# A state product in three f32r passes at the end of the slot, and gates that leave PSUM through silu

### What does this kernel compute?

```python
proj = hidden_states @ in_proj_w.T
gate, xBC, dt = jnp.split(proj, [INTER, INTER + CONV_DIM], axis=-1)
...
xBC = jax.nn.silu(jnp.swapaxes(conv, 1, 2))
...
scores = jnp.einsum('bclhn,bcshn->bchls', Cc, Bc) * Lmat
Ydiag = jnp.einsum('bchls,bcshp->bclhp', scores, xdt)
decay_states = jnp.exp(cs[..., -1:] - cs)
states = jnp.einsum('bclhn,bchl,bclhp->bchpn', Bc, decay_states, xdt)
...
    new = carry * cd[:, :, None, None] + st
...
Yoff = jnp.einsum('bclhn,bchpn,bchl->bclhp', Cc, prev, jnp.exp(cs))
Y = (Ydiag + Yoff).reshape(Bsz, S, H, P) + x * D[None, None, :, None]
...
yg = y * jax.nn.silu(gate)
yg_g = yg.reshape(Bsz, S, NG, GROUP)
rstd = jax.lax.rsqrt(jnp.mean(jnp.square(yg_g), axis=-1, keepdims=True) + EPS)
out = (yg_g * rstd).reshape(Bsz, S, INTER) * norm_w
return out @ out_proj_w.T
```

### What was edited?

The state product becomes three f32r products (high x high, high x low, low x high), and moves behind the output projection, to the end of the slot. VectorE splits the transposed B as it copies it from PSUM; ScalarE writes the high half of the decayed `xdt` behind `gated`, and GpSimd the low half behind `squares`. `xdtd` and its halves have one buffer each; the squares are summed in place of `ysq`, without a tile of their own; VectorE's state update stands behind `y_low`. The sum of squares is multiplied by one column of ones and not 128. The five late gates leave PSUM by ScalarE with silu, and the silu at the end of slot 7 covers the other three.

```diff
-        ident, tri, ones, a_col = (const[:, 0:P], const[:, P:2 * P], const[:, 2 * P:3 * P],
-                                   const[:, 3 * P:3 * P + 1])
+        ident, tri, one, a_col = (const[:, 0:P], const[:, P:2 * P], const[:, 2 * P:2 * P + 1],
+                                  const[:, 2 * P + 1:2 * P + 2])
...
-        scores_ps, btok_ps, sq_ps = misc_ps[:, 0:P], misc_ps[:, P:2 * P], xT_ps[:, 0:P]
+        scores_ps, btok_ps, sq_ps = misc_ps[:, 0:P], misc_ps[:, P:2 * P], xT_ps[:, 0:1]
...
                 last.then_inc(y_mm, 1)
+
+            def state_product(sl):
                 if leaves(sl):
-                    pe.wait_ge(xdtd_up, n_leave(sl) + 1)
-                    pe.wait_ge(btok_up, sl.s * U + sl.k // 2 + 1)
+                    pe.wait_ge(xd_lo, n_leave(sl) + 1)
+                    pe.wait_ge(b_lo, sl.s * U + sl.k // 2 + 1)
                     if sl.q0 > 0:
                         pe.wait_ge(st_up, n_leave(sl))
-                    pe.matmul(st_ps[:], btok[:, sl.k // 2 % 2], xdtd[:, r], start=True, stop=True).then_inc(st_mm, 1)
+                    c = sl.k // 2 % 2
+                    split3(st_ps[:], lambda _: bhi[:, c], lambda _: blo[:, c], lambda _: xdhi[:], lambda _: xdlo[:],
+                           1, True, True).then_inc(st_mm, 1)
...
                         if stage is out_project or sl.k % 2 == 0:
                             stage(sl.at(-1))
+                if sl.cur:
+                    state_product(sl)
...
-                    act.activation(gate[p][:, c], proj_ps[j % RING][:], ACT.Copy).then_inc(gate_raw, 1)
+                    act.activation(gate[p][:, c], proj_ps[j % RING][:],
+                                   ACT.Copy if c < RAW_GATES else ACT.Silu).then_inc(gate_up, 1)
...
             def silu_gate(sl):
                 p = 1 - sl.par
-                act.wait_ge(gate_raw, ACT_GATES * (sl.s + 2))
-                act.wait_ge(gate_raw_v, (XT - ACT_GATES) * (sl.s + 2))
-                act.activation(gate[p][:], gate[p][:], ACT.Silu).then_inc(gate_silu, 1)
+                v = gate[p][:, 0:RAW_GATES]
+                act.wait_ge(gate_up, XT * (sl.s + 1) + RAW_GATES)
+                act.activation(v, v, ACT.Silu).then_inc(gate_silu, 1)
...
+            def decayed_hi(sl):
+                act.wait_ge(xdtd_up, n_leave(sl) + 1)
+                act.wait_ge(st_mm, n_leave(sl))
+                act.activation(xdhi[:], xdtd[:], ACT.Copy).then_inc(xd_hi, 1)
...
                 if sl.prev:
                     gated(sl.at(-1))
+                if sl.cur and leaves(sl):
+                    decayed_hi(sl)
...
                 for i in range(RING):
-                    if sl.k < X_SILU_SLOT:
-                        for j in now[max(i, early):i + 1]:
-                            leave_projection(sl, j)
+                    for j in now[max(i, early):i + 1]:
+                        leave_projection(sl, j)
                     split_w(sl.at(1), then[i:i + 1])
-                    if i == 0 and sl.proj and sl.k == X_SILU_SLOT:
+                    if i == 1 and sl.proj and sl.k == X_SILU_SLOT:
                         silu_x(sl)
...
-                if sl.q0 >= 2:
-                    pool.wait_ge(st_mm, n_leave(sl) - 1 if sl.k >= 2 else LEAVE * sl.s)
-                pool.tensor_tensor(heads(xdtd[:, r]), heads(xdt[:, r]), dend[:, r].unsqueeze(2).to_broadcast([P, HH, HD]),
+                if sl.q0 > 0:
+                    pool.wait_ge(xd_lo, n_leave(sl))
+                pool.tensor_tensor(heads(xdtd[:]), heads(xdt[:, r]), dend[:, r].unsqueeze(2).to_broadcast([P, HH, HD]),
                                    ALU.mult).then_inc(xdtd_up, 1)
+
+            def decayed_lo(sl):
+                pool.wait_ge(xd_hi, n_leave(sl) + 1)
+                pool.tensor_tensor(xdlo[:], xdtd[:], xdhi[:].bitcast(F32), ALU.subtract).then_inc(xd_lo, 1)
...
                 if sl.prev:
                     squares(sl.at(-1))
+                if sl.cur and leaves(sl):
+                    decayed_lo(sl)
                 feed_forward(sl, ffn_norm_root, None, None)
                 split_w(sl.at(1))
...
-            def leave_gate(sl, tiles):
-                p = 1 - sl.par
-                for j in tiles:
-                    c = KIND_INDEX[j]
-                    dve.wait_ge(proj_mm, PT * (sl.s + 1) + j + 1)
-                    if c == ACT_GATES and sl.q0 >= 0:
-                        dve.wait_ge(y_gated, START + sl.s * SLOTS)
-                    dve.tensor_copy(gate[p][:, c], proj_ps[j % RING][:]).then_inc(gate_raw_v, 1)
...
-                if leaves(sl):
-                    update_state(sl)
                 dve.wait_ge(y_sum, sl.n() + 1)
                 dve.wait_ge(gate_silu, sl.s + 1)
+                dve.wait_ge(gate_up, XT * (sl.s + 1))
                 dve.tensor_tensor(v, v, gate[sl.par][ytile(sl)], ALU.mult).then_inc(y_gated, 1)
...
-                dve.tensor_copy(btok[:, sl.k // 2 % 2], btok_ps).then_inc(btok_up, 1)
+                c = sl.k // 2 % 2
+                dve.tensor_copy(bhi[:, c], btok_ps).then_inc(b_hi, 1)
+                dve.wait_ge(b_hi, sl.s * U + sl.k // 2 + 1)
+                dve.tensor_tensor(blo[:, c], btok_ps, bhi[:, c].bitcast(F32), ALU.subtract).then_inc(b_lo, 1)
...
                     y_low(sl.at(-1))
+                    if leaves(sl.at(-1)):
+                        update_state(sl.at(-1))
```

More of the change, by code:

```diff
@@ L44 @@
 X_SILU_SLOT = 6
-ACT_GATES = TILES[:FIRST_TILE[X_SILU_SLOT]].count("g")
+RAW_GATES = TILES[:FIRST_TILE[X_SILU_SLOT]].count("g")
 LAST_FREE = STEPS % 2
@@ L92, in build @@
         xdt = sb("xdt", [P, 2, HC])
-        xdtd = sb("xdtd", [P, 2, HC])
+        xdtd = sb("xdtd", [P, HC])
+        xdhi = sb("xdhi", [P, HC], F32R)
+        xdlo = sb("xdlo", [P, HC], F32R)
         state = sb("state", [P, 2, HC])
-        btok = sb("btok", [P, 2, P])
+        bhi = sb("bhi", [P, 2, P], F32R)
+        blo = sb("blo", [P, 2, P], F32R)
         dend = sb("dend", [P, 2, HH])
@@ L101, in build @@
         sqs = sb("sqs", [P, P])
-        sq2 = sb("sq2", [P, 2, P])
         ms, rstd = sb("ms", [P, 1]), sb("rstd", [P, 1])
         mhalf = sb("mhalf", [P, U])
-        const = sb("const", [P, 3 * P + 1])
-        ident, tri, ones, a_col = (const[:, 0:P], const[:, P:2 * P], const[:, 2 * P:3 * P],
-                                   const[:, 3 * P:3 * P + 1])
+        const = sb("const", [P, 2 * P + 2])
+        ident, tri, one, a_col = (const[:, 0:P], const[:, P:2 * P], const[:, 2 * P:2 * P + 1],
+                                  const[:, 2 * P + 1:2 * P + 2])
         dtb = sb("dtb", [P, 1])
@@ L160, in build @@
         w_hi, w_lo, proj_mm = sem("w_hi"), sem("w_lo"), sem("proj_mm")
-        gate_raw_v = sem("gate_raw_v")
-        tap0, taps, gate_raw, x_silu, gate_silu = (sem("tap0"), sem("taps"), sem("gate_raw"),
+        tap0, taps, gate_up, x_silu, gate_silu = (sem("tap0"), sem("taps"), sem("gate_up"),
                                                    sem("x_silu"), sem("gate_silu"))
@@ L168, in build @@
         o_hi, o_lo = sem("o_hi"), sem("o_lo")
-        x_tr, scores_mm, btok_up, xdt_up, xdtd_up = (sem("x_tr"), sem("scores_mm"), sem("btok_up"),
-                                                     sem("xdt_up"), sem("xdtd_up"))
+        x_tr, scores_mm, xdt_up, xdtd_up = sem("x_tr"), sem("scores_mm"), sem("xdt_up"), sem("xdtd_up")
+        b_hi, b_lo, xd_hi, xd_lo = sem("b_hi"), sem("b_lo"), sem("xd_hi"), sem("xd_lo")
         seg_masked, seg_exp, cdec_exp, dend_arg, dend_exp, cend_up, seg_up, cdec_up = (
@@ L451, in project @@
                             pe.wait_ge(taps, last_tap(step, c))
-                        elif c < ACT_GATES:
-                            pe.wait_ge(gate_raw, ACT_GATES * step + c + 1)
                         else:
-                            pe.wait_ge(gate_raw_v, (XT - ACT_GATES) * step + c - ACT_GATES + 1)
+                            pe.wait_ge(gate_up, XT * step + c + 1)
                     r = j % RING
@@ L475, in sum_squares @@
                     pe.wait_ge(xdt_up, sl.n() + 3)
-                pe.matmul(sq_ps, sqs[:], ones, start=True, stop=True).then_inc(sq_mm, 1)
+                pe.matmul(sq_ps, sqs[:], one, start=True, stop=True).then_inc(sq_mm, 1)
             def prepare(sl):
@@ L493, in prepare @@
                         pe.wait_ge(seg_up, sl.n())
-                        pe.wait_ge(btok_up, sl.s * U + u)
+                        pe.wait_ge(b_lo, sl.s * U + u)
                     pe.transpose(btok_ps, bc[p][:, 0, tok], ident)
@@ L529, in turn @@
                 if f < 2:
-                    pe.wait_ge(gate_raw_v, (XT - ACT_GATES) * STEPS)
-                    pe.wait_ge(gate_raw, ACT_GATES * STEPS)
+                    pe.wait_ge(gate_up, XT * STEPS)
                     pe.wait_ge(taps, last_tap(STEPS - 1, CONV - 1))
@@ L648, in gated @@
                 act.activation(yhi[:], v, ACT.Copy).then_inc(y_hi, 1)
-                act.wait_ge(sq_part, START + sl.n())
+                if sl.q0 > 0:
```

(26 more changed lines are left out.)

### What does the profiler show before the change?

One profiled execution on the slowest core, in us unless ns is written; L12 is line 12 of the kernel. 1 busy time (PEld: TensorE's weight loads), 2 busy tenths in 40 slices (PEclk: granted clock), 3 DMA queues, 4 the chain that ended last, 5 costly groups with the idle time before them and its releaser, 6 DMA issues.

```text
span 1688.8 us, 28719 instructions
## 1 busy us (share of the span) xinstructions
PE 1620.3 (96%) x9812; PEld 1287.1 (76%) x9812; DVE 1399.2 (83%) x2055; ACT 1165.6 (69%) x2255; POOL 1027.3 (61%) x1039
## 2 busy tenths in 40 slices
PE   5989999999999999999999999999999999999897
PEld 4767878777787877877787777878777787877676
DVE  5779697987969789795988969698896969889696
ACT  3586776767677676767667686766868676686751
POOL 2357566666756666664766657576665757666552
PEclk9999999999999999999999999999999999999999
DMA  3563233334224333424433333343333324333221
GB/s 117 149 168 102 93 121 122 119 107 134 91 100 126 121 120 107 131 91 146 132 103 125 101 118 116 100 135 103 115 111 112 122 92 142 103 113 107 84 92 37
DMA packets 104671, 191.09 MB, mean 113 GB/s; under 512 B 28496, under 2 KB 31696, under 8 KB 104016
## 3 DMA queue, kind: packets, MB, share of 16 engines
q1 hardware_dynamic: 104528, 189.26, 34.7%
HBM read 183.45 MB, written 5.77 MB: 112 GB/s over the span
## 4 chain that ended last, share of the span: by engine, by line
PE 55%; ACT 17%; DVE 16%; issue 7%; POOL 2%; DMA 1%; SPq 0%; DVEq 0%; ACTq 0%; POOLq 0%
PE proj_ps L393 28%; PE out_ps L393 13%; ACT seg L669 6%; DVE olo L1018 5%; PE y_ps L511 4%; PE y_ps L516 3%; PE st_ps L524 3%; ACT gate L642 2%; DVE seg L1061 2%; PE xT_ps L489 2%; ACT ysq L650 1%; ACT ohi L682 1%; ACT L660 1%; DVE xs L964 1%; ACT L642 1%
## 5 line engine op out<-in xcount | busy, mean ns | idle before, releaser
L745 POOL TENSOR_TENSOR wlo<-wraw,whi 128x512 fp32r<-128x512 f32 x288 | 367.1, 1293 | 259.7 <-ACT whi L594 259.7
L393 PE MATMUL proj_ps<-hThi,whi 128*128 128x512 f32 x1152 | 464.2, 403 | 12.1 <-POOL wlo L745 4.2
L393 PE MATMUL proj_ps<-hThi,wlo 128*128 128x512 f32 x1152 | 452.4, 393 | 0.0
L393 PE MATMUL proj_ps<-hTlo,whi 128*128 128x512 f32 x1152 | 450.6, 391 | 0.0
L669 ACT ACTIVATE seg<-seg,dtcs 128x128 f32<-128x128 f32 x1024 | 312.4, 388 | 92.3 <-POOL seg L777 92.3
L805 POOL TENSOR_TENSOR sq<-ysq 128x256 f32<-128x256 f32 x128 | 115.4, 902 | 331.8 <-ACT ysq L650 331.8
L964 DVE SCALAR_TENSOR_TENSOR xs<-proj_ps,par,xs 128x511 f32<-128x511 f32 (+2 forms) x384 | 286.1, 745 | 18.8 <-ACT xs L620 9.8
L393 PEld LDWEIGHTS proj_ps<-hThi,whi 128*128 128x128 f32 x1152 | 218.0, 189 | 56.9 <-POOL wlo L745 6.5
L393 PEld LDWEIGHTS proj_ps<-hThi,wlo 128*128 128x128 f32 x1152 | 217.4, 189 | 47.9
L393 PEld LDWEIGHTS proj_ps<-hTlo,whi 128*128 128x128 f32 x1152 | 218.3, 189 | 42.6 <-issue 0.2
L393 PE MATMUL out_ps<-ohi,yhi 128*128 128x512 f32 x512 | 227.2, 444 | 1.1 <-DVE ylo L1013 1.0
(11 more groups left out here) (149 smaller groups left out, 2744.5 us busy)
## 6 DMA issues: line engine op xcount, KB each, us to landing
wraw<-in_w SPq DMA_DIRECT2D x288, 256.0 KB, 3.0
csb<-cs_scratch SPq DMA_DIRECT2D x128, 512.0 KB, 4.1
oraw<-in_ow SPq DMA_DIRECT2D x128, 256.0 KB, 2.7
acc<-in_x SPq DMA_DIRECT2D x2, 1024.0 KB, 6.7
out<-acc SPq DMA_DIRECT2D x8, 256.0 KB, 2.0
hT_scratch<-ohi SPq DMA_DIRECT2D x1, 1024.0 KB, 4.9
hT_scratch<-olo SPq DMA_DIRECT2D x1, 1024.0 KB, 6.9
dtcs_scratch<-gate SPq DMA_DIRECT2D x16, 64.0 KB, 3.6
```

The lines of the kernel that those rows point to most:

```text
L393: last = pe.matmul(out, a(kt), m(kt), start=start and kt == 0 and i == 0, stop=stop and kt == n_k - 1 and i == 2)
L745: pool.tensor_tensor(wlo[:, j % RING], wraw[:, j % RING], whi[:, j % RING].bitcast(F32), ALU.subtract).then_inc(w_lo, 1)
```

### How fast was the old version?

| | before |
|---|---|
| time, median of 3 runs | 1689.0 us (1688.95 to 1691.27) |
| profiled execution | 1690.6 us, span 1688.8 us |
| granted TensorE clock | 0.99 of full speed |
| TensorE matmul (PE) | 1620.3 us busy, 96% |
| TensorE weight load (PEld) | 1287.1 us busy, 76% |
| VectorE (DVE) | 1399.2 us busy, 83% |
| ScalarE (ACT) | 1165.6 us busy, 69% |
| GpSimd (POOL) | 1027.3 us busy, 61% |
| chain that ended last | PE 55%, ACT 17%, DVE 16%, issue 7%, POOL 2%, DMA 1% |

### Faster or slower?

The edit cost 4.9% of the run time.

| | before | after |
|---|---|---|
| time, median | 1689.0 us | 1772.8 us (1768.9 to 1775.2, 4 runs) |
| ratio, 95% interval | | 1.0492 [1.0473, 1.0512] |
| span of the profiled execution | 1688.8 us | 1772.2 us |
| step of 8 slots, median | 98.8 us | 104.2 us |

What follows compares the result with a forecast made beforehand. The prediction took TensorE, busy 1620.3 of 1688.8 us, to bound the kernel. It summed 35 + 7 = 42 us, and a little for the turn of the step, to 44 us saved: 1645 us, between 1630 and 1667.

Steps and rivals of the forecast that it cites:

- What is added lies mostly beside the path: New ScalarE high halves (96 x 0.62 us), GpSimd low halves (96 x 1.29 us) and 64 small VectorE operations would mostly cost nothing.
- The term of 35 us: On TensorE, three f32r products take 0.69 us where the plain state product takes 1.05, 96 times: 35 us saved.
- The term of 7 us: On TensorE, the sum of squares, 0.22 us in 64 slots, shrinks to one column and saves half: 7 us.
- The 2 us a step at the turn: At the change of step the chain loses 2.8 us, the high half costs 0.62: about 2 us in each of 16 steps.
- The slower end: State product or next projections wait 0.7 us a slot for GpSimd's low half in 128 slots: 90 us, about 1735; slower 0.07.

Runs made afterwards that it cites:

- the gates alone: Kernel before with the late gates by ScalarE with silu, one-column sum of squares and squares summed in place; state product and update as before: 1680.9 us.
- the kernel with the operand rounded once: Changed kernel, but GpSimd writes the decayed xdt once, rounded to f32r, without high or low half; three passes stay at the slot's end: 1714.4 us.

### Why was the prediction wrong?

The forecast was a gain of 44 us, to 1645 us; the kernel took 1772.8 us, 84 us more than before. The main cause is that the faster product was bought with a later place and with split operands, and both fall on the stretch of each step, from slot 7 to slot 2, in which ScalarE, VectorE and GpSimd set the pace. Added part by part, with the gates already changed (1681 us), the kernel went to 1694 us with the state update moved, 1717 with the product moved too, 1714 with three f32r passes on an operand rounded once, 1745 with its high half on ScalarE, and 1773 with its low half on GpSimd. So moving cost 36 us, the high half 31 and the low half 28; the gates gave 8 us back, and the passes in the new place 3, hardly clear of the noise. No one part explains the loss, and the shares hold for this order of adding them: the gates, worth 8 us alone, cost 13 on top of the state part (1760.0 us with the gates of before, 1772.8 with the new ones).

- **"What is added lies mostly beside the path" was the step that failed.** It rested on TensorE's 96% busy share, on 80 us of the chain that never left TensorE (801 to 881 us), and on GpSimd's idle time of 331.8 and 259.7 us over the whole span. But the first 25 of those 80 us lie in the one turn of the step where TensorE had just stood 4.1 us for the second batch's input and then waited for nothing in slot 2; in 13 of the other 14 turns it waits 1.3 us there, and the 43.2 us ahead of that sum of squares run mostly through the other engines. In slots 0 to 2 their fixed orders follow one another, so that what is added to one delays the next. The high half stood in ScalarE's order ahead of the decays and waited 1.78 us in slot 0 for GpSimd's decayed `xdt`, which was itself late because the late gates and a table load now stood ahead of the weights' high halves. With that one call moved behind the exponentials the changed kernel took 1756.7 us, 16 us less. Without the low half, the high half made slot 0 2.4 us longer and slots 1 and 2 no longer.
- **The low half had a price on VectorE that the sum did not have.** In slot 1 two splits of the output weights took 3.44 us beside GpSimd's low halves, and 1.41 us without. Without the low half the changed kernel took 1745.2 us, and slot 1 13.3 instead of 14.5 us.
- **The place was not priced at all.** The sum has no term for the product's move to the end of the slot or for the later state update. In slot 2 the plain product had filled a gap in which TensorE waits for the squares' sum; at the end of the slot it left the wait at 1.66 us and not 0.58, and came on top. The stretch that TensorE sets, from the sum of squares in slot 2 to `gated` in slot 7, grew from 55.6 to 57.0 us a step. With the update moved and the product left it was 56.1 us, as the product then waits for the update (26.5 us over the span); that wait is gone once the product moves too, so the 36 us cannot be divided between the two.
- **The term of 35 us, 0.36 us saved on each of 96 state products, was mis-sized.** The product does take 0.69 us, as forecast, but that is behind the output projection, where the plain product takes 0.86; behind the scan the two take 0.90 and 1.05. So three passes save 0.15 to 0.17 us and not 0.36. About 0.2 us of the old 1.05 come with the change from the scan's half-width tiles and stay, in the product or in the projection behind the scan (2.96 instead of 2.75 us). And only three products a step, of slots 3 to 5, lay on the stretch that TensorE sets: 0.52 us a step. With nothing moved and the operand rounded once, not split, the three passes gave 8 to 11 us.
- **The term of 7 us for the one-column sum of squares was nothing.** With nothing moved the sum fell from 0.22 to 0.12 us and the output projection behind it rose from 2.75 to 2.86 us: 2.97 us before, 2.98 after.
- **The 2 us a step at the turn, from the late gates, were 0.7.** Two us in each of 16 steps would be 32 us, but the sum took in 2 of them, as if the rest only let the other savings through. VectorE's 1.84 us did leave the chain there and the silu fell from 3.63 to 1.49 us; the stretch from slot 7 to slot 2 shrank from 43.24 to 42.55 us with the gates alone.
- **The slower end came by another way than the one named.** Projections waiting for weights behind the low half were the fear, at 90 us. In the trace after the change the projection's products wait 4.2 us for these in the whole span and its weight loads 6.0 us, against 4.2 and 6.5 before, and the state product waits for nothing.

TensorE's clock adds to it. After the wait for the squares' sum in slot 2, 2.98 us in the step looked at, the granted clock was 0.53 for 6.4 us, nearly all of it at 1.2 GHz, and the next output projection took 5.33 us instead of 2.75. The Trainium skill, page "TensorE: Matmul & The Clock Gate", section "HAM oscillation — how this bites in real kernels", tells of matmul bursts that start at the low clock after idle gaps; this trace agrees. Between 200 and 1500 us of the trace the clock stood at 1.2 GHz for 48 us after the change, for 3 us before, and for 7 us without the low half. The projection took nearly twice as long at 1.2 GHz, so by an estimate the 45 us more cost at most about 22 us; part of that TensorE would have waited anyway, since without the low half it waits 1.0 us in slot 4 of a step and with it 0.2. It is no first cause, since without the low half it all but goes while 56 of the 84 us stay.

What stays open: the high half, made behind the exponentials, still left slot 0 at 16.7 us, where the kernel with the operand rounded once takes 15.6, and what the remaining 1.1 us are was not tried. Nor was the product moved without the update.

### What carries over to other kernels?

Price a change in the stretch where it lands, not by the busy shares of the whole span: an engine at 96% can still stand in the shadow of others for over two fifths of each step, and there its savings were worth nothing here, while operations added to the others counted. Before moving work to the end of a stage, look at what it was filling; a product that runs while its engine waits anyway costs next to nothing, and moved behind the wait it is paid for in full. A gain measured alone need not last either: the gates gave 8 us alone and cost 13 on top of the rest. Work in place first: the gates and the three passes with nothing moved, and the operand rounded once, took 1670.3 us; that kernel leaves out the low part of the decayed `xdt`, so it is not the same product.

### What did the runs show of the hardware?

- Working side by side costs VectorE time where it reads both inputs from SBUF: its product of y with the gates took 0.87 us on average before, 0.95 with the gates alone, 1.14 us after the change and 1.04 us with the change's low halves left out, while its taps, which read one input from PSUM, stayed at 0.75 us before and after.
- A product of three f32r passes that follows the scan's half-width tiles takes 0.90 us, and 0.69 us behind the output projection; a plain fp32 product takes 1.05 and 0.86 us in the same places. The 0.2 us follow the scan and not the product, since the output projection takes 2.96 and not 2.75 us when it comes next.
